# Attention on one core: where the output is turned back, who splits the maxima, a new table of small jobs

**Profiler page.** How to read it: one execution, slowest core, us unless ns; L and a number is a source line. 1 busy time by engine, 2 the same in 40 slices (tenths; PEclk the granted TensorE clock), 3 DMA queues, 4 the chain that set the end, 5 groups by cost and what they waited for, 6 DMA issues and landing times. The chain is left out here.

```text
span 1120.7 us, 16982 instructions
## 1 busy us (share of the span) xinstructions
PE 851.5 (76%) x4978; PEld 532.6 (48%) x4979; DVE 719.7 (64%) x1530; ACT 603.6 (54%) x1271; POOL 358.7 (32%) x345
## 2 busy tenths in 40 slices
PE   0567999999989899998884767429935999968771
PEld 0434344343434344343323666318834887857661
DVE  3447888787878878777723788563302666625776
ACT  1214777676766777676773666323302776743442
POOL 9323131404123140400001444216670111134783
PEclk9859999999999999999997877659967999979996
DMA  5054555545545554334102211002221455421443
GB/s 182 24 110 85 124 114 133 119 115 119 123 100 111 115 133 96 85 83 91 30 1 58 67 52 52 1 15 87 84 103 61 145 174 172 156 91 55 124 126 112
DMA packets 68706, 107.22 MB, mean 96 GB/s; under 512 B 9634, under 2 KB 38818, under 8 KB 68642
## 3 DMA queue, kind: packets, MB, share of 16 engines
q1 hardware_dynamic: 59618, 79.15, 29.5%
q0 software_dynamic: 9024, 27.27, 7.3%
HBM read 55.53 MB, written 50.33 MB: 94 GB/s over the span
## 5 line engine op out<-in xcount | busy, mean ns | idle before, releaser
L372 DVE TENSOR_REDUCE negmax<-ring 128x2 f32<-128x1024 f32 x256 | 310.2, 1220 | 88.8 <-PE ring L528 87.1
L327 ACT ACTIVATE probs<-score 128x512 f32<-128x512 f32 x512 | 282.3, 599 | 92.0 <-PE score L540 90.0
L540 PE MATMUL score<-q_st,k_st 64*128 64x512 f32 x512 | 203.1, 458 | 18.5 <-ACT probs L327 17.8
L528 PE MATMUL ring<-k_st,q_st 48*128 48x512 f32 x512 | 174.6, 465 | 12.0 <-DMA k_st<-turned 6.0
L540 PEld LDWEIGHTS score<-q_st,k_st 64*128 64x128 f32 x512 | 82.5, 185 | 159.4 <-ACT probs L327 92.6
L550 PE MATMUL av<-probs,v_aug 128*32 128x512 f32 x1024 | 136.4, 604 | 2.0 <-ACT probs L327 1.2
L157 POOL TENSOR_TENSOR scratch<-qk_raw,cos 128x512 f32<-128x512 f32 x30 | 38.3, 1278 | 266.0 <-ACT qk_raw L284 264.4
L1215 POOL DMA_INDIRECT rows_in<-O,slots_i x64 | 64.0, 999 | 59.0 <-DVE slots_i L1201 32.1
L528 PEld LDWEIGHTS ring<-k_st,q_st 48*128 48x128 f32 x512 | 67.9, 190 | 26.7 <-DVE negmax L372 13.2
L1401 POOL DMA_INDIRECT e_picked<-rows_out,slots_i x64 | 65.6, 1025 | 24.0 <-issue 17.0
L1308 DVE TENSOR_TENSOR m_xlo<-m_bx,m_xhi 128x256 fp32r<-128x256 f32 x80 | 34.0, 425 | 52.3 <-ACT m_xhi L1289 52.3
(11 more groups left out here) (211 smaller groups left out, 1977.7 us busy)
## 6 DMA issues: line engine op xcount, KB each, us to landing
q_st<-turned SPq DMA_DIRECT2D x96, 128.0 KB, 4.3
k_st<-turned SPq DMA_DIRECT2D x96, 128.0 KB, 4.3
rows_in<-zero SPq DMA_DIRECT2D x20, 512.0 KB, 4.9
m_rows<-rows_in SPq DMA_DIRECT2D x40, 256.0 KB, 2.7
rows_out<-m_y POOLq DMA_DIRECT2D x20, 512.0 KB, 3.4
X<-in_x SPq DMA_DIRECT2D x8, 512.0 KB, 7.0
turned<-turned_hiq SPq DMA_DIRECT2D x16, 256.0 KB, 2.0
turned<-turned_loq SPq DMA_DIRECT2D x16, 256.0 KB, 2.0
```

Of the source, the lines that this page charges most:

```text
L327: nc.scalar.activation(probs[r // 2 % 2][r % 2][:, a, :], score[:, a, :], ACT.Exp, scale=HD ** -0.5).then_inc(exp_done, 1)
L372: nc.vector.tensor_reduce(negmax[Gn % 2][:, p, t, :], ring[RING_AT["nat", (Gn, p, t)] % 2][:, :, :], AX.X, ALU.max, negate=True).then_inc( ...
L528: last = nc.tensor.matmul(half[:, a, :], q[rows, t * P:(t + 1) * P], k[rows, :], start=True, stop=True)
L540: nc.tensor.matmul(score[:, a, :], k[rows, kt * P:(kt + 1) * P], q[rows, :], start=True, stop=True).then_inc(sc_ps, 1)
```

**Starting point.**

| what | value |
|---|---|
| median of 3 runs | 1130.45 us (1128.2 to 1133.66) |
| the profiled execution: time, span | 1122.5 us, 1120.7 us |
| mean granted TensorE clock | 0.905 of full speed |
| busy share of the span: PE, DVE, ACT, POOL | 76%, 64%, 54%, 32% |
| PE busy, 90 to 585 us | 447.95 us of 495 us |
| PE busy, 0 to 90 us | 35.9 us of 90 us |
| granted clock, 47.7 to 69.6 us and 69.6 to 90 us | 0.50, 0.58 |
| granted clock, 90 to 585 us | 0.99 |

**Computes.**

```python
def attn(x, w_qkv, w_out, b_out):
    q, k, v = jnp.split(x @ w_qkv, 3, axis=-1)      # 8 x 512 x 256 each
    q, k, v = (heads(q), heads(k), heads(v))        # 16 heads of 16
    q = q * cos + rotate_half(q) * sin
    k = k * cos + rotate_half(k) * sin
    dots = jnp.einsum('bhid,bhjd->bhij', q, k) * hd ** -0.5
    attn = jax.nn.softmax(dots, axis=-1)
    out = jnp.einsum('bhij,bhjd->bhid', attn, v)
    return out.transpose(0, 2, 1, 3).reshape(b, n, H * hd) @ w_out + b_out

x = x + layernorm(attn(layernorm(x), ...))
x = x + layernorm(ffn(layernorm(x), ...))
```

**Modification.**

- Turning back the output of a group (four transposes) is no longer a use of `ring` in round 3: it is a small job `n` in `misc`, in round 5 of the next group. `ring` then alternates by tile alone.
- The split of the maxima goes from VectorE (six instructions) to POOL (three), with another layout of `negmax` and `parts`.
- The table of small jobs is new: a list for the first groups and one of period four for the rest. Both turns of a pair of groups no longer stand in adjacent rounds.
- The zero and one rows of `q_st` and `k_st` are no longer written by POOL memsets of whole tiles, but by 12 transfers from two small tiles; ScalarE and TensorE no longer wait for them, the stores of turned operands do.
- Batch 0 is turned in full (four jobs) before the second batch is normalised; batch 1's transposes and projections follow among the first natural scores.

```diff
-    ROUNDS = [(G, r) for G in range(-4, NGT) for r in range(8) if (G, r) >= (-4, 6)]
-    TAIL = (NGT, 0)
+    ROUNDS = [(G, r) for G in range(-5, NGT) for r in range(8)]
+    TAIL = [(NGT, r) for r in range(4)]
...
+    FIRST = {(-5, 1): ("turn", 0, 0), (-5, 4): ("turn", 0, 1), (-5, 6): ("turn", 1, 0), (-4, 0): ("turn", 1, 1),
+             (-2, 2): ("xt", 1, 0), (-2, 4): ("xt", 1, 1), (-2, 6): ("qk", 1, 0), (-1, 0): ("qk", 1, 1),
+             (-1, 4): ("qk", 1, 2), (-1, 6): ("qk", 1, 3), (0, 5): ("turn", 2, 0), (0, 7): ("turn", 2, 1),
+             (1, 0): ("turn", 3, 0), (1, 2): ("turn", 3, 1), (0, 4): None, (0, 6): None, (1, 1): ("xt", 2, 0), (1, 4): ("xt", 2, 1),
+             (1, 6): ("qk", 2, 0), (2, 0): ("qk", 2, 1), (2, 2): ("qk", 2, 2), (2, 4): ("qk", 2, 3), (3, 1): None,
+             (3, 2): ("turn", 4, 0)}
+    STEADY = {(0, 0): ("turn", 1), (0, 1): ("v", 0), (0, 2): ("v", 1), (0, 4): ("xt", 0), (0, 6): ("xt", 1),
+              (1, 1): ("qk", 0), (1, 6): ("qk", 1), (2, 0): ("qk", 2), (2, 4): ("qk", 3),
+              (3, 1): ("turn", 0), (3, 4): ("turn", 0), (3, 6): ("turn", 1)}
...
         if r == 3:
             return ("m", G + 1, 0) if 0 <= G + 1 < NGT else None
-        if r in (6, 7):
-            return ("turn", turn_at(G), r - 6) if turn_at(G) is not None else None
-        if r in (1, 5):
-            what, n = A_TURN[(G + A_LEAD) % NG * 2 + r // 4]
...
+        if (G, r) in FIRST:
+            return FIRST[G, r]
+        if r == 5:
+            return ("n", G - 1, 0) if G > 0 else None
...
     # sync_engine
+        for i in range(3):
+            for st, rows in ((q_st, zero_rows), (k_st, one_rows)):
+                for a in range(2):
+                    sp.dma_start(st[i][64 * a + 48:64 * a + 64, :, :].bitcast(F32),
+                                 rows[:, :].unsqueeze(1).broadcast_to([HD, 4, N])).then_inc(rows_set, 16)
+        sp.wait_ge(rows_set, 16 * 12)
+        for J in range(2):
+            for kind in range(2):
+                store(J, kind)
+                place(J, kind)
...
     # gpsimd_engine
-        for st in q_st + k_st:
-            last = nc.gpsimd.memset(st[:, :, :].bitcast(F32), 0.0)
-        last.then_inc(zero_done, 1)
-        pool.wait_ge(zero_done, 2)
-        for st in k_st:
-            for a in range(2):
-                last = nc.gpsimd.memset(st[64 * a + 32:64 * a + 64, :, :].bitcast(F32), 1.0)
-        last.then_inc(consts, 1)
-        pool.wait_ge(consts, 1)
+        nc.gpsimd.memset(zero_rows[:, :], 0.0)
+        nc.gpsimd.memset(one_rows[:, :], 1.0).then_inc(consts, 1)
...
+        def max_split(Gn):
+            maxima = negmax[Gn % 2][:, :, :].rearrange("p t i -> p (t i)")
+            pool.wait_ge(max_done, Gn * 8 + 8)
+            if Gn > 0:
+                pool.wait_ge(mt_ps, Gn)
+            nc.gpsimd.tensor_copy(part_r[:, :], maxima).then_inc(nm_hi, 1)
+            pool.wait_ge(nm_hi, Gn + 1)
+            nc.gpsimd.tensor_copy(parts[:, :, 0], part_r[:, :].bitcast(F32)).then_inc(nm_done, 1)
+            nc.gpsimd.tensor_tensor(parts[:, :, 1], maxima, part_r[:, :].bitcast(F32), ALU.subtract).then_inc(nm_done, 1)
...
+        for G in range(-1, NGT):
+            if G == -1:
+                rope(1, 0)
+                rope(1, 1)
+            if G + 1 < NGT:
+                max_split(G + 1)
...
     # vector_engine
-            if r == 2 and 0 <= G + 1 < NGT:
-                max_split(G + 1)
-            if normalised_at(G, r) is not None:
-                normalise(normalised_at(G, r))
+            if before and before[0] == "n":
+                normalise(before[1])
+            if (G, r) == (-4, 1):
+                for t in range(QT):
+                    norm_apply(1, t)
...
     # tensor_engine, misc_free and misc_job
+            elif what == "n":
+                pe.wait_ge(on_done, Gm + 1)
...
+            elif what == "n":
+                pe.wait_ge(ot_done, Gm + 1)
+                for t in range(QT):
+                    last = nc.tensor.transpose(misc[:, t * P:(t + 1) * P], o_t[:, t * P:(t + 1) * P], ident[:, :])
+                last.then_inc(nt_ps, 1)
...
-        pe.wait_ge(consts, 1)
```

More of the change, by code:

```diff
@@ L45, in attention @@
     halves = sb("halves", [P, QT])
+    one_rows = sb("one_rows", [HD, N])
+    zero_rows = sb("zero_rows", [HD, N])
     zero = sb("zero", [P, D])
@@ L66, in attention @@
     turned = nc.dram_tensor("turned", (2, 2, 2, P, N), F32, kind="Internal").ap()
-    negmax = [sb(f"negmax{i}", [P, 2, QT, 2]) for i in range(2)]
-    parts = sb("parts", [P, QT, 2, 2, 2])
-    part_r = sb("part_r", [P, QT, 2, 2], F32R)
+    negmax = [sb(f"negmax{i}", [P, QT, GH]) for i in range(2)]
+    parts = sb("parts", [P, QT * GH, 2])
+    part_r = sb("part_r", [P, QT * GH], F32R)
     max_rows = sb("max_rows", [2 * GH, N], F32R)
@@ L81, in attention @@
         sem(x) for x in "zero_done filled x_first x_rest w_loaded tables".split())
-    w_hi_done, w_split, consts, ones_v, stats_done, aggr_done = (
-        sem(x) for x in "w_hi_done w_split consts ones_v stats_done aggr_done".split())
+    w_hi_done, w_split, consts, rows_set, ones_v, stats_done, aggr_done = (
+        sem(x) for x in "w_hi_done w_split consts rows_set ones_v stats_done aggr_done".split())
     var_done, rstd_done, xn_done, xt_ps, xth_done, xtl_done = (
@@ L114, in av_at @@
         return (Ga, kt) if 0 <= Ga < NGT else None
-    def normalised_at(G, r):
-        return G - 1 if r == 3 and G > 0 else None
     A_JOBS = [("xt", 0), ("xt", 1), ("qk", 0), ("qk", 1), ("qk", 2), ("v", 0), ("qk", 3), ("v", 1)]
[L120 to L126, removed]
+    FIRST = {(-5, 1): ("turn", 0, 0), (-5, 4): ("turn", 0, 1), (-5, 6): ("turn", 1, 0), (-4, 0): ("turn", 1, 1),
[4 rows of a table added]
+             (3, 2): ("turn", 4, 0)}
+    STEADY = {(0, 0): ("turn", 1), (0, 1): ("v", 0), (0, 2): ("v", 1), (0, 4): ("xt", 0), (0, 6): ("xt", 1),
+              (1, 1): ("qk", 0), (1, 6): ("qk", 1), (2, 0): ("qk", 2), (2, 4): ("qk", 3),
+              (3, 1): ("turn", 0), (3, 4): ("turn", 0), (3, 6): ("turn", 1)}
     def misc_at(G, r):
@@ L131, in misc_at @@
             return ("m", G + 1, 0) if 0 <= G + 1 < NGT else None
-        if r in (6, 7):
-            return ("turn", turn_at(G), r - 6) if turn_at(G) is not None else None
-        if r in (1, 5):
-            what, n = A_TURN[(G + A_LEAD) % NG * 2 + r // 4]
[L136 to L140, removed]
-    MISC_BEFORE = {now[2]: before[2] for before, now in zip(MISC, MISC[1:])}
[L142 to L145, removed]
-        if normalised_at(G, r) is not None:
-            RING.append(("n", normalised_at(G, r)))
-    RING_AT = {use: i for i, use in enumerate(RING)}
+        if (G, r) in FIRST:
+            return FIRST[G, r]
+        if r == 5:
+            return ("n", G - 1, 0) if G > 0 else None
+        if (G % NG, r) not in STEADY:
+            return None
+        what, n = STEADY[G % NG, r]
+        if what == "turn":
+            b = (G + 5) // NG
+            return (what, 2 * b + n, int((G % NG, r) in ((0, 0), (3, 4)))) if 2 <= b < B else None
+        b = {"v": G + 4, "xt": G + 8, "qk": G // NG * NG + 8}[what] // NG
+        return (what, b, n) if (1 if what == "v" else 2) <= b < B else None
+    MISC = [(G, r, misc_at(G, r)) for G, r in ROUNDS if misc_at(G, r)] + [(NGT, 1, ("n", NGT - 1, 0))]
+    MISC_BEFORE = {now[2]: before[2] for before, now in zip(MISC, MISC[1:])}
     def number(Gn, p, t):
@@ L171, in norm_at @@
     def norm_at(G):
-        b = (G + A_LEAD + 1) // NG
-        return b if (G + A_LEAD + 1) % NG == 0 and 2 <= b < B else None
+        b = (G + 9) // NG
+        return 2 if G == 0 else b if G % NG == 3 and 3 <= b < B else None
     def sync_engine(sp):
@@ L209, in sync_engine @@
         sp.wait_ge(consts, 1)
[L210 to L215, removed]
+        for i in range(3):
[9 more added lines that the diff above has]
+        for G in range(-1, NGT):
+            J = G // 2 + 2
+            if G == 0:
+                store(2, 0)
+            if G == 1:
+                store(2, 1)
+                place(2, 0)
+                place(2, 1)
+                store(3, 0)
+                store(3, 1)
+            if G % NG == 3 and 3 < (G + 5) // 2 < NGT // 2:
+                store((G + 5) // 2, 0)
+                store((G + 5) // 2, 1)
+            loading = G > 0 and G % 2 == 0 and J < NGT // 2
+            if loading:
                 place(J, 0)
+            if G % NG == 0 and G > 0 and J + 1 < NGT // 2:
+                store(J + 1, 0)
+                store(J + 1, 1)
             if 0 <= G + 1 < NGT:
                 place_maxima(G + 1)
-            if turning:
+            if loading:
                 place(J, 1)
@@ L230, in gpsimd_engine @@
         last.then_inc(ones_v, 1)
-        for st in q_st + k_st:
-            last = nc.gpsimd.memset(st[:, :, :].bitcast(F32), 0.0)
-        last.then_inc(zero_done, 1)
-        pool.wait_ge(zero_done, 2)
-        for st in k_st:
-            for a in range(2):
```

(62 more changed lines are left out.)

**After the run.** Change in run time: +0.75%.

The changed kernel took 1135.25 us, the kernel before 1128.94 us (medians of 28 runs each); the ratio is 1.0075, 95% interval 1.0055 to 1.0096. The change made the kernel slower by 0.75%, where 1116 us and a gain were forecast.

What follows compares the result with a forecast made beforehand. The prediction took a start where nothing overlaps, then TensorE as the limit, about 92% busy at 15.4 us per group. It summed 1130 less 16 for the start plus 2 for the groups to 1116 us, range 1101 to 1130.

Steps and rivals of the forecast that it cites:

- The start: Up to the first exponent scores: transfers replace 16 us of memsets, scores near 78 us, 16 us gained.
- The split of maxima on POOL frees TensorE: In the groups: TensorE's idle before the maxima's transposes, 7.8 us in 330 us, can be taken away.
- The job behind the turning back: Next job in misc, three groups of four: waits for VectorE's reduction, division and products, about 1 us each, 0.8 us per group.
- These waits only replace others: Over 32 groups: about 0.8 us per group of idle removed, new waits take its place; about 2 us lost.
- Short rounds without a job: In the groups: moving jobs to even rounds leaves odd rounds short of work; no size of its own.
- The way to the other side: Waits behind the turning back cost 1.3 us more per group than they replace, 42 us, ending at 1156 us; slower 0.16.

Runs made afterwards that it cites:

- the start alone: The kernel before, with only the constant rows by transfers and without the waits of ScalarE and TensorE for them; ratio 0.9848 to the kernel before.

**Why the prediction was wrong.**

The kernel became 0.75% slower because TensorE had to wait, in 17 places of the attention loop, until VectorE had read the turned output out of the bank of small jobs. VectorE did that round's maximum first, so TensorE stood idle for about 0.9 us each time, 14.8 us in all, and its clock fell to half behind some of these waits. With nothing but the order of these two steps of VectorE exchanged, the loop took 492.3 us instead of 516.3 us, about as long as before the change (493.5 us), and the kernel was 1.28% faster than before (ratio 0.9872, 0.9825 to 0.9920).

- *The start: 16 us gained, first exponent scores near 78 us.* Right. They came at 79.1 us, 15.0 us sooner. The memsets of the operand tiles, counted as 16 us, took 21.5 us (5.29, 5.29 and 10.97 us); the normalisation behind them came 16.4 us sooner. With only these memsets replaced by the 12 transfers, in the kernel before, the first scores came at 76.8 us and the kernel was 1.52% faster, so this part alone gives the gain; that turning batch 0 in full before the second batch adds to it was not shown.
- *The split of maxima on POOL frees TensorE.* Right in the loop: the transposes of maxima waited 9.2 us for their parts before and not at all after. With the split back on VectorE they waited 11.9 us and the loop was 5.3 us longer, but the first scores came 3.6 us sooner and the kernel's time was the same within its interval.
- *The job behind the turning back waits about 1 us, in three groups of four.* Right as a mechanism, and the size of one wait was right too: 0.87 us on average. In all it was 14.8 us, less than the 0.8 us per group that the sum had for it (26 us over 32 groups), since such a job stood in 17 places only.
- *These waits only replace others, so 32 groups lose about 2 us.* This is the step that failed; the loop lost 22.8 us. The gains set against these waits were there: the turns no longer waited for the turn before them (11.6 us), nor the maxima for their parts (9.2 us), and, which the forecast had not counted, nothing waited for the ring any more (7.2 us); 28.0 us in all. But other waits took their place, 26 us in all. TensorE now waited for VectorE's read-outs of the same bank elsewhere: ahead of the turning back (9.0 us, half of it for the turned operands and half for the transposes of the input), the projections of values (4.1 us) and the maxima (1.4 us). The waits for exponents, the mark of rounds short of work, which the forecast named and left inside its 2 us, rose from 17.8 to 26.5 us. And 3.0 us went to the maxima of group 1, whose transfers stand behind a store in the queue. So the waits for the output product came almost wholly on top.
- *TensorE's clock was not in the sum at all.* The loop's 22.8 us are 13.9 us of more idle time and 8.9 us of more busy time for the same matmuls. In the changed kernel the granted clock fell to half six times in the loop. A batch stretch without a fall took 66.40 us, one with two falls 69.24 us. With the maxima of group 1 sent ahead of the stores, the wait of 3.0 us and the fall behind it were both gone and the loop 5.6 us shorter.
- *Short rounds without a job.* Real, but not the main cause. With the turning back put into the ring again the waits for its read-out vanished, yet round 5 stood empty, the waits for exponents rose to 38.5 us, and only 9.6 us of the loop came back. With the three jobs behind the turning back moved from round 6 to the empty round 7, the loop was 23.8 us shorter and the kernel 1.55% faster than before. With VectorE's two steps exchanged round 7 stayed empty, the waits for exponents were 24.8 us, and the loop was as short all the same.

The way to the other side named in the prediction, waits behind the turning back that cost 1.3 us more per group than they replace, was the one that came about, at 0.7 us per group with the clock's share in it; its chance was put too low, because the gains set against it were not followed to where the same bank is read out next.

That the busy time hangs on these waits through the clock is borne out by where it fell. Between 110 and 500 us it fell five times in the changed kernel, twice with the split back on VectorE and four times with group 1's maxima ahead of the stores, and each of these eleven falls began within 1 us behind the same pair of waits: some 0.95 us for the output product and then 0.6 us for an exponent. In the kernel before, in the same with only its memsets replaced, and in the changed kernel with the turning back in the ring again or with the output ahead of the maximum it did not fall there; with the three jobs in round 7, where 4.0 us of these waits were left, it fell once. Open is why only some of these pairs, 5 of 17 places in the changed kernel, were followed by a fall: with the split on VectorE the loop had 12 us more idle time than the changed kernel and fewer falls. Each kernel was profiled once, and it was not tried to change the idle time without changing the waits.

**What to carry to other kernels.**

Where several jobs share one PSUM bank, the price of a job is also the read-out that the job behind it must wait for: look at what the reading engine does first in that round, and put the short read-out ahead of the long work that nobody waits for yet. When work moves from one place to another, follow each wait that is booked as a gain to the place where the same buffer is read next, before it enters the sum. And a change of many parts should be timed in parts: here the start alone made the kernel 1.52% faster, and two steps in the wrong order cost more than that.

**What the runs showed of the hardware.**

Small gaps can cost twice, once as idle time and once as a slower clock behind them. In the changed kernel TensorE had been idle for 0.93 us and, two rounds later, for 0.60 us, in a loop in which it is about 88% busy; then the same instructions took longer:

```profile
351.97 0.66 PE L520 MATMUL misc<-identity,qk 128*128 128x128 f32 x4 [0.93 <-DVE O L417]
...
353.89 0.62 PE L559 MATMUL score<-q_st,k_st 64*128 64x512 f32 x1 [0.60 <-ACT probs L361]
...
355.01 1.93 PE L569 MATMUL av<-probs,v_aug 128*32 128x512 f32 x8
```

The products with the values took 1.93 us instead of 1.07 us; from 353.89 to 356.90 us the granted clock was 0.53 on average. From 373.8 to 377.5 us, in a like place one group later, it was 0.60 on average, a mix of its two levels, 1.2 and 2.4 GHz. Not every such pair of gaps is followed by a fall: behind waits of 0.94 us and 0.60 us at 238.31 and 240.23 us the granted clock stayed at 1.00. The Trainium skill says in "TensorE: Matmul & The Clock Gate" (What's actually happening) that the slow level is the default and activity lifts it. The trace agrees: in the kernel before, the granted clock was 0.50 from 47.7 to 69.6 us, where TensorE was busy for 7.22 of 21.9 us, and 0.99 from 90 to 585 us, where it was busy for 447.95 of 495 us.

VectorE can be held up by POOL's memsets. In the kernel before, an addition over 128x4 took 8.45 us, from 6.72 us to the end of POOL's full-width memsets at 15.15 us; in the changed kernel, where those memsets are gone, it took 0.17 us for the first batch. For the next batch it took 1.20 us, beside a POOL product of 1.28 us, and the two ended together at 23.5 us. The Trainium skill, in "SBUF — State Buffer" (Who interferes with whom), lists `tensor_scalar`, the instruction used here, among those that can contend with POOL for a shared pair of ports and then block in full; these durations agree.
